# Wider stack transfers, weights spread over the plan, folding later, and a second expert bank at the end

## The chip, the cores and the metric

The kernel runs on one core of one Trainium2 chip. The metric is the device time of one launch in microseconds; lower is better. All times of the profile below are counted from the start of the profiled span.

## The reference

Four layers are applied one after the other to x of 8 batches, 512 positions and 128 features, each as x = x + layernorm(layer(layernorm(x))), all in float32:

- attention with 16 heads of 8 features, scores divided by the square root of 8, and a linear position bias: minus the distance times 0.5 to the power of the head's number; softmax, values, output projection with bias;
- a base projection plus eight low-rank experts of rank 8, weighted by a softmax router;
- an RWKV-like mixing: a learned layernorm, three mixes of each row with the row before it, products with Wk, Wv and Wr, two first-order scans along the positions, their quotient gated by a sigmoid, and Wo;
- a mixture of eight experts, hidden width 512, relu, of which the two with the largest gate count; all eight are computed and weighted by a share that is zero for six.

## The kernel before

**A plan of slots.** `make_plan` (L77) writes every step of the whole kernel with a time in "slots", sorts them, and each engine walks the sorted list and issues its own part of each step (`run_plan`, L167). So the order on every engine's queue is fixed at build time, and an engine that waits for something holds back all its later steps. There are 16 slots to a batch. Slot s of batch b carries four score events (`event`): four head tiles of pass 1 (matmul `ps<-k_stack,q_stack` of TensorE at L758, then a reduce to row maxima on VectorE at L975) and, `LAG` = 6 slots later, four of pass 2 (`ps<-q_stack,k_stack` at L771, then exp on ScalarE at L607, a multiply on GpSimd at L516, and the product with the values, `weigh`). L694 is the line of the helper `mm`, which records nearly all matmuls; L705 that of the transposes, L541 that of ScalarE's copies out of the shared PSUM bank (`from_misc`).

**Preparing a batch.** Steps at negative slots (`PREPARE`) normalise x, make q and k, and split each into three bf16 parts (high, middle, low). SyncE stores the parts to DRAM (`store_parts`, L379: 12 transfers of 64 KB) and reads them back into two stacks of 64 + 64 partitions (`stack`, L389: for each half of the heads 6 transfers of 8 rows into `q_stack` and 3 of 24, 16 and 8 rows into `k_stack`; each row is 8 KB, 192 rows a batch). `SLOTS` lists which (q part, k part) pair stands in each group of 8 rows. Pass 1 of a batch waits until all its stack transfers have landed (L752). Batch 0 is prepared before slot 0, batch 1 during batch 0's slots 0 to 10, and so on.

**Row maxima.** After each four slots of pass 1 the maxima are transposed (`max_t`, at slots 4.19, 8.19, 12.19 and 16.19 of a batch) and SyncE sends them by four small DMAs into rows of `q_stack` (`max_rows`, L405). Pass 2 of the same head group, which begins at slots 6, 10, 14 and 18, waits for them (L768).

**Weights.** `load_weights` (L549) on ScalarE waits for batch 0's stack transfers and then issues 38 DMAs in one go at slot -6: small weights, `w1` and `w2` (2 MB each). At slots 12.8 to 15.3 follow `tables` (L557, L909), eight `fold` steps (L714 and L561: a product of `w1` of one expert with a matrix that takes off the last feature's column, and its copy back), `fold_gate`, `b1_rows`, `bias_out` (the value bias folded into the output bias, L729 and L917) and `centre` (L950: the row means taken off four weights, so that the means behind them are zero).

**The chain of a batch.** Attention's output, the low-rank layer, the mixing and the gate (`CHAIN`) run at slots 23.9 to 38.4 after the batch's slot 0, so beside the scores of the next batches; the experts run from slot 40 (`MOE_AT`), two blocks of hidden width 128 a slot: `expert_up` (L833, into PSUM bank `BANK_Z`), relu on ScalarE (`hidden_block`, L659) and `expert_down` (L844, one block behind). Each `expert_up` waits for the relu of the block before it, since there is one bank. The chain's products and all the folds share one PSUM bank, `misc`: the next user waits for the last one's copy. The scores of batch 7 end at slot 133; the experts go on until slot 168.

Of the kernel before, what the change touches and what calls it, by code (L numbers as in the profile page):

```python
# [28 lines left out]
SLOTS = [(0, 0), (0, 1), (0, 2), (1, 0), (1, 1), (2, 0)]  # L29
# [8 lines left out]
RUNS = [(0, 3, 0), (3, 2, 1), (5, 1, 2)]  # L38
# [34 lines left out]
STACK_DMAS = 2 * (len(SLOTS) + len(RUNS))  # L73
STACKS_AT, STACKS_EVERY = -9.9, 0.25


def make_plan():  # L77
# [8 lines left out]
    add(-6.0, "weights", 0)  # L86
    add(12.8, "tables", 0)
    for e in range(EXPERTS):
        add(12.9 + 0.25 * e, "fold", 0, e)
    for k, name in enumerate(("fold_gate", "b1_rows", "bias_out")):  # L90
        add(14.9 + 0.1 * k, name, 0)
    add(15.3, "centre", 0)
# [41 lines left out]
def units_of(s, e):  # L134


    top, low = s, s - LAG
    up = (top // STEPS, HG * (top % STEPS) + e) if top < STEPS * BATCH else None
    down = (low // STEPS, HG * (low % STEPS) + e) if low >= 0 else None
    return up, down  # L140

# [37 lines left out]
def layer_norms_attention_lora_wkv_moe_kernel(nc, t):  # L179
    ctx = ExitStack()  # L180
    with ctx:
# [9 lines left out]
        def tiles(ap, w=D):  # L191
# [95 lines left out]

        shares = nc.dram_tensor("shares", (2, EXPERTS, SEQ), F32, kind="Internal").ap()
# [6 lines left out]
            qk_hi qk_rest1 qk_mid qk_lo parts_stored stacks_loaded  # L295
# [22 lines left out]
            (bo[:], t["bo"].partition_broadcast(P)),  # L318
# [6 lines left out]
            (w_gate[:], t["w_gate"]), (b1[:], t["b1"]), (b2[:], t["b2"]),  # L325
            (w1[:], t["w1"].rearrange("e d h -> d e h"))]
        for g in range(GROUPS):
            for half in range(2):
                to, of = DH * (HG * g + 2 * half), DH * head(g, 2 * half)
                loads += [(wo[to:to + 2 * DH, :], t["wo"][of:of + 2 * DH, :]),  # L330
                          (bv[to:to + 2 * DH, :], t["bv"][of:of + 2 * DH].rearrange("(p o) -> p o", o=1))]
        loads_w = [(w2[:], t["w2"].rearrange("e (n p) d -> p (e n) d", p=P))]
# [5 lines left out]
        def _(sp):  # L338
# [21 lines left out]

            def b1_rows_out(_):
                sp.wait_ge(S["misc_free"], use("b1_rows", 0) + 1)
                sp.dma_start(w1[P - 1:P, :, :].rearrange("p e h -> p (e h)"), b1_rows[:]).then_inc(S["b1_stored"], 16)
# [15 lines left out]
            def store_parts(b):  # L379
                if b > 0:  # L380
                    sp.wait_ge(S["stacks_loaded"], at(b, 0, STACKS))
                for part, made in enumerate(("qk_hi", "qk_mid", "qk_lo")):
                    for i in range(2):
                        sp.wait_ge(S[made], at(b, i + 1, 2))
                        for half in range(2):
                            sp.dma_start(in_rows[i][half, part].rearrange("d h n -> h d n"),  # L386
                                         qk_parts[i][HALF * half:HALF * half + HALF, part, :]).then_inc(S["parts_stored"], 16)

            def stack(b, k):  # L389
                if k == 0:  # L390
                    sp.wait_ge(S["parts_stored"], at(b, 1, 1) * 192)
                    if b >= 2:
                        sp.wait_ge(S["exp_done"], at(b - 2, UNITS, UNITS))
                half, k = k % 2, k // 2
                if k < len(SLOTS):
                    lo, n, part, i = DH * k, DH, SLOTS[k][0], 0
                    src = in_rows[0][half, part]
                else:
                    first, run, _ = RUNS[k - len(SLOTS)]
                    lo, n, i = DH * first, DH * run, 1  # L400
                    src = in_rows[1][half, 0:run].rearrange("k d h n -> (k d) h n")
                lo += HALF * half
                sp.dma_start((q_stack, k_stack)[i][lo:lo + n, b % 2, :, :], src).then_inc(S["stacks_loaded"], 16)
# [22 lines left out]
            def store(b):  # L426
# [5 lines left out]
                "first_loads": first_loads, "constants": constants, "b1_rows": b1_rows_out,  # L432
# [105 lines left out]
        def _(act):  # L538
# [10 lines left out]
            def load_weights(_):  # L549
                act.wait_ge(S["zeroed"], 1)  # L550
                act.wait_ge(S["stacks_loaded"], STACKS)
                for dst, src in loads:
                    act.dma_start(dst, src).then_inc(S["loaded"], 16)  # L553
                for dst, src in loads_w:
                    act.dma_start(dst, src).then_inc(S["loaded_w"], 16)
# [14 lines left out]
            def queries(b):  # L570
                if b == 0:
                    act.wait_ge(S["q_scale_s"], 3)
                else:
                    act.wait_ge(S["qk_lo"], at(b, 0, 2))
                    act.wait_ge(S["parts_stored"], at(b, 0, 1) * 192)
# [83 lines left out]
            def hidden_block(b, n):  # L659
# [4 lines left out]
                act.activation(hidden[:, n % 2, :], ps[:, BANK_Z, :], ACT.Relu).then_inc(S["hidden_s"], 1)  # L664
# [27 lines left out]
        def _(pe):  # L692
# [21 lines left out]
            def fold_in(b, e):  # L714
                if e == 0:
                    pe.wait_ge(S["loaded"], LOADED)
# [12 lines left out]
            def bias_out(b):  # L729
                misc_free("bias_out", b)  # L730
                pe.wait_ge(S["bv_wide_s"], 1)
                mm(misc[:, 0:D], fold[:], wo[:]).then_inc(S["misc_ready"], 1)
# [100 lines left out]
            def expert_up(b, n):  # L833
# [6 lines left out]
                if k >= 1:  # L840
                    pe.wait_ge(S["hidden_s"], k)
                mm(ps[:, BANK_Z, :], w1[:, e, m * P:(m + 1) * P], x_share[:, (EXPERTS * b + e) % 2, :]).then_inc(S["z_mm"], 1)

            def expert_down(b, n):  # L844
                if n == 0:
                    if b == 0:
                        pe.wait_ge(S["loaded_w"], LOADED_W)
                    else:
# [27 lines left out]
        def _(dve):  # L876
# [40 lines left out]
            def bias_values(b):  # L917


                dve.wait_ge(S["misc_ready"], use("b1_rows", b) + 1)  # L920
                dve.tensor_copy(fold[:], bv[:].to_broadcast([P, P])).then_inc(S["bv_wide_s"], 1)
# [271 lines left out]
```

## Time and profile before

| | us |
|---|---|
| median of 3 runs | 1116.32 (1116.22 to 1117.97) |
| profiled execution, its own time | 1116.33 |
| profiled execution, span from first to last instruction | 1114.5 |

Busy times in the profiled span: matmuls 971.3 us, VectorE 617.3, ScalarE 585.5, GpSimd 471.2. A window of the profile is a stretch of the span with each engine's busy time and instruction count; "PEclk" is TensorE's granted clock as a share of full speed, "DMA share" the mean busy share of the 16 DMA engines and "GB/s" what they moved. In a timeline row the first number is the start, the second the duration, and the bracket says how long the engine was idle just before and what ended that.

### The profile page before, as it was taken

The page shows a single profiled execution, that of the slowest core. Times are in us where ns is not written, and L with a number is a line of the kernel's source. Part 1 is how long each engine was busy: PE and PEld are TensorE (multiplying, and loading weights), DVE is VectorE, ACT ScalarE, POOL GpSimd, SP SyncE. Part 2 cuts the span into 40 slices and gives each one's busy share as a digit, 9 for nine tenths or more (in the row PEclk, how much of TensorE's full clock was granted, in tenths as well). Part 3 has the DMA queues.
Part 4 walks back from the last instruction along what each step waited for, and adds up shares of the span by engine and source line. Part 5 has one row for each costly group of instructions (what it writes and reads, how often), then busy time and mean ns, then how long its engine had stood idle before and what let it go on. Part 6 is the DMA issues. An engine that isn't in the chain of part 4 may idle for free.

```text
span 1114.5 us, 13735 instructions
## 1 busy us (share of the span) xinstructions
PE 971.3 (87%) x4085; PEld 349.4 (31%) x4085; DVE 617.3 (55%) x2063; ACT 585.5 (53%) x1133; POOL 471.2 (42%) x864
## 2 busy tenths in 40 slices
PE   2137777776999999999999999999999999989997
PEld 1011112212333343333333332334233333433332
DVE  2247557576657666766676656756676653324100
ACT  4026565445556656575566556655555556433332
POOL 3014354435454455455455445634543454331110
PEclk9998888768999999999999999999999999999999
DMA  3463022003300240015101420132001100200200
GB/s 76 84 185 68 2 55 41 10 6 84 55 29 16 70 79 29 11 44 107 32 11 44 87 53 11 39 80 55 20 1 40 34 11 14 66 20 0 67 20 10
DMA packets 40921, 49.15 MB, mean 44 GB/s; under 512 B 8333, under 2 KB 28998, under 8 KB 39302
## 3 DMA queue, kind: packets, MB, share of 16 engines
q1 hardware_dynamic: 35708, 43.54, 17.0%
q10 hardware_dynamic: 5138, 4.73, 1.5%
q8 instruction: 33, 0.54, 0.2%
q14 instruction: 42, 0.34, 0.1%
HBM read 39.18 MB, written 8.52 MB: 43 GB/s over the span
## 4 chain that ended last, share of the span: by engine, by line
PE 67%; DVE 13%; issue 5%; DMA 4%; POOL 3%; ACT 3%; SPq 3%; ACTq 2%; POOLq 0%; DVEq 0%
PE ps L694 63%; DVE biased L975 4%; PE ps L705 2%; DMA x_row<-shares 2%; ACTq L553 2%; SPq L386 1%; DVE mixed L1050 1%; DMA k_stack<-qk_parts_dram 1%; PE ps L795 1%; POOL x_share L527 1%; DVE den L1058 1%; DMA shares<-share_t 1%; PE ps L777 1%; DVE x_res L942 1%; POOL probs L516 1%
## 5 line engine op out<-in xcount | busy, mean ns | idle before, releaser
L975 DVE CUSTOM_DVE_ANT_0 biased<-ps,band 128x512 bf16<-128x512 f32 x512 | 330.7, 683 | 241.2 <-PE ps L694 240.0
L516 POOL TENSOR_TENSOR probs<-probs,near 128x128 f32<-128x128 f32 x512 | 242.8, 482 | 338.2 <-ACT probs L607 332.2
L607 ACT ACTIVATE probs<-ps 128x512 f32<-128x512 f32 x512 | 279.0, 597 | 55.8 <-PE ps L694 54.8
L664 ACT ACTIVATE hidden<-ps 128x512 f32<-128x512 f32 x256 | 152.6, 596 | 250.8 <-PE ps L694 250.4
L694 PE MATMUL ps<-hidden,w 128*128 128x512 f32 x512 | 282.1, 633 | 0.0
L694 PE MATMUL ps<-x_share,w 128*128 128x512 f32 x512 | 269.0, 607 | 3.4 <-ACT hidden L664 1.9
L694 PE MATMUL ps<-k_stack,q_stack 60*128 60x512 bf16 x512 | 172.1, 408 | 50.4 <-DMA k_stack<-qk_parts_dram 24.4
L694 PE MATMUL ps<-q_stack,k_stack 62*128 62x512 bf16 x512 | 165.1, 401 | 4.7 <-DMA q_stack<-max_parts 3.2
L694 PE MATMUL ps<-probs,v_aug 128*9 128x512 f32 x1024 | 144.7, 639 | 6.5 <-POOL probs L516 6.5
L694 PEld LDWEIGHTS ps<-hidden,w 128*128 128x128 f32 x512 | 81.3, 188 | 149.8 <-issue 100.5
L527 POOL TENSOR_TENSOR x_share<-x_row,h_t_d 128x512 f32<-128x512 f32 x64 | 81.6, 1276 | 105.1 <-DMA x_row<-shares 56.8
L694 PEld LDWEIGHTS ps<-x_share,w 128*128 128x128 f32 x512 | 87.0, 191 | 95.3 <-issue 66.5
L694 PEld LDWEIGHTS ps<-k_stack,q_stack 60*128 60x128 bf16 x512 | 32.9, 95 | 214.6 <-issue 119.1
L932 DVE BATCH_NORM_STATS2 stats_do<-normed_do 128x6 f32<-128x128 f32 x32 | 6.9, 279 | 69.6 <-ACT normed_do L541 69.6
L985 DVE TENSOR_SCALAR max_parts<-ps 16x128 bf16<-16x128 f32 x32 | 8.8, 274 | 61.3 <-PE ps L777 61.3
L975 DVE DVE_READ_ACCUMULATOR2_ANT maxima<- 128x1 f32 x512 | 41.5, 81 | 0.0
L694 PEld LDWEIGHTS ps<-q_stack,k_stack 62*128 62x128 bf16 x512 | 31.0, 95 | 17.1 <-issue 6.8
L694 PEld LDWEIGHTS ps<-probs,v_aug 128*9 128x9 f32 x1024 | 15.3, 89 | 58.2 <-issue 40.2
L495 POOL TENSOR_TENSOR qk<-qk,qk_parts 128x512 f32<-128x512 f32 x16 | 18.3, 1161 | 31.4 <-ACT qk_parts L578 28.9
L705 PE MATMUL ps<-ident,normed_a 128*128 128x128 f32 x32 | 6.5, 339 | 27.3 <-ACT normed_a L620 27.3
L1071 DVE RECIPROCAL den<-den 128x512 f32<-128x512 f32 x8 | 26.8, 3353 | 0.3
L795 PE MATMUL ps<-ident,heads_t 128*128 128x128 f32 x128 | 20.1, 281 | 5.3 <-ACT heads_t L615 5.3
(211 smaller groups left out, 913.8 us busy)
## 6 DMA issues: line engine op xcount, KB each, us to landing
x_row<-shares SPq DMA_DIRECT2D x64, 256.0 KB, 3.9
qk_parts_dram<-qk_parts SPq DMA_DIRECT2D x96, 64.0 KB
q_stack<-qk_parts_dram SPq DMA_DIRECT2D x96, 64.0 KB
k_stack<-qk_parts_dram SPq DMA_DIRECT2D x16, 192.0 KB
x_in<-in_x SPq DMA_DIRECT2D x8, 256.0 KB, 3.9
k_stack<-qk_parts_dram SPq DMA_DIRECT2D x16, 128.0 KB
w<-in_w ACTq DMA_DIRECT2D x1, 2048.0 KB
q_stack<-max_parts SPq DMA_DIRECT2D x128, 2.0 KB
```

Of the source, the lines that this page charges most:

```text
L386: sp.dma_start(in_rows[i][half, part].rearrange("d h n -> h d n"), qk_parts[i][HALF * half:HALF * half + HALF, part, :]).then_inc(S["parts ...
L495: pool.tensor_tensor(qk[i][:], qk[i][:], qk_parts[i][:, 0, :], ALU.subtract).then_inc(S["qk_rest1"], 1)
L516: pool.tensor_tensor(block_, block_, near[:, head(g, r), :], ALU.mult).then_inc(S["near_done"], 1)
L527: pool.tensor_tensor(x_share[:, n % 2, :], x_row[:, n % ROW_RING, :], h_t_d[:, b % 2, :], ALU.mult).then_inc(S["x_share_s"], 1)
L553: act.dma_start(dst, src).then_inc(S["loaded"], 16)
L607: act.activation(probs[:, step % 2, r, :], ps[:, BANK_EXP[v % 2], :], ACT.Exp, scale=SLOPES[head(step // NT, r)]).then_inc(S["exp_done"], 1)
L664: act.activation(hidden[:, n % 2, :], ps[:, BANK_Z, :], ACT.Relu).then_inc(S["hidden_s"], 1)
L694: return pe.matmul(out, lhs, rhs, start=start, stop=stop, skip_group_check=True, **kw)
L705: last = pe.transpose(misc[:, i * P:(i + 1) * P], src(i), ident[:])
L795: last = pe.transpose(misc[:, i * P:(i + 1) * P], heads_t[:, i * P:(i + 1) * P], ident[:])
L975: dve.tensor_tensor_reduce(biased[:, u % 2, :], ps[:, BANK_MAX[u % 2], :], band[:, (NT - 1 - i) * P:(NT - 1 - i) * P + SEQ], 1.0, LOWEST, ...
L1071: dve.reciprocal(den[:], den[:]).then_inc(S["winv_s"], 1)
```

## The change

- `stack`: the 18 transfers of a batch become 12, each of 16 rows (128 KB). `SLOTS` and the places of the parts in DRAM (`PLACES`) are reordered, so that the two q parts of a transfer lie side by side in DRAM. For k, two of three transfers read one part twice (`to_broadcast` with 2 outermost, stride 0), and the third reads two parts that don't touch. The first 8 transfers wait for the high and middle parts only, the last 4 for the low ones (`low_stored`). They are spaced 0.4 slots apart instead of 0.25.
- Weights: 30 small DMAs on ScalarE are now steps of their own, one every 0.2 slots from slot -1.9. `w1` and `w2` go to SyncE as 16 DMAs of 256 KB, one every 0.5 slots from slot 4.5. `wo` is loaded once more in its original order into the still unused `moe_t`, and `bv` once.
- `tables` move from slot 12.8 to 19.85, `bias_out` from 15.1 to 19.9 and `centre` from 15.3 to 20.3. The eight folds move from 12.9 to 14.65 to slots 24.75 to 31.75, one a slot, `fold_gate` to 32.75 and `b1_rows` to 33.75.
- Experts: from block 190 on (slot 135, when pass 1 no longer uses its banks) `expert_up` alternates between `BANK_Z` and `BANK_MAX[0]`, and waits for the relu of the block before the last.

The diff, cut to its core (left out are the semaphore names, ScalarE's waits for the stored parts, which follow `low_stored`, and the registration of the new steps):

```diff
@@ -26,7 +26,7 @@
-SLOTS = [(0, 0), (0, 1), (0, 2), (1, 0), (1, 1), (2, 0)]
+SLOTS = [(0, 0), (1, 0), (0, 1), (1, 1), (2, 0), (0, 2)]
 BIAS_ROW = DH * len(SLOTS)
...
@@ -35,7 +35,7 @@
-RUNS = [(0, 3, 0), (3, 2, 1), (5, 1, 2)]
+PLACES = [(1, 2, 0), (0, 1, 2)]
 SLOPES = [0.5 ** h for h in range(HEADS)]
...
@@ -70,8 +70,9 @@
     (56.36, "expert_sum"), (57.1, "yt"), (57.4, "stats_do"), (57.9, "res_d")]
-STACK_DMAS = 2 * (len(SLOTS) + len(RUNS))
-STACKS_AT, STACKS_EVERY = -9.9, 0.25
+WEIGHT_DMAS = 30
+STACK_DMAS = 2 * len(SLOTS)
+STACKS_AT, STACKS_EVERY = -9.9, 0.4
...
@@ -83,13 +84,17 @@
     add(-29.0, "constants", 0)
-    add(-6.0, "weights", 0)
-    add(12.8, "tables", 0)
+    for k in range(WEIGHT_DMAS):
+        add(0.2 * k - 1.9, "weights", 0, k)
+    for k in range(2 * EXPERTS):
+        add(0.5 * k + 4.5, "expert_weights", 0, k)
+    add(19.85, "tables", 0)
+    add(19.9, "bias_out", 0)
+    add(20.3, "centre", 0)
     for e in range(EXPERTS):
-        add(12.9 + 0.25 * e, "fold", 0, e)
-    for k, name in enumerate(("fold_gate", "b1_rows", "bias_out")):
-        add(14.9 + 0.1 * k, name, 0)
-    add(15.3, "centre", 0)
+        add(24.75 + e, "fold", 0, e)
+    for k, name in enumerate(("fold_gate", "b1_rows")):
+        add(32.75 + k, name, 0)
     for b in range(BATCH):
...
@@ -138,6 +143,19 @@
     return up, down
+def bank_of_block(k):
+    late = k // 2 + MOE_AT > STEPS * BATCH + LAG
+    return (BANK_Z, BANK_MAX[0])[k % 2] if late else BANK_Z
+def blocks_before(k):
+    return k - 1 if bank_of_block(k) != bank_of_block(k - 1) else k
...
@@ -315,21 +335,21 @@
         loads = [
-            (bo[:], t["bo"].partition_broadcast(P)),
+            (bv[:], t["bv"].rearrange("(p o) -> p o", o=1)), (wo_plain, t["wo"]), (bo[:], t["bo"].partition_broadcast(P)),
             (w_rm[:, 0:LORA_E], t["route_w"]), (w_rm[:, LORA_E:], t["lora_a"]),
...
             (wkk[:], t["wkk"]), (wkv_[:], t["wkv"]), (wkr[:], t["wkr"]), (wko[:], t["wko"]),
-            (w_gate[:], t["w_gate"]), (b1[:], t["b1"]), (b2[:], t["b2"]),
-            (w1[:], t["w1"].rearrange("e d h -> d e h"))]
+            (w_gate[:], t["w_gate"]), (b1[:], t["b1"]), (b2[:], t["b2"])]
         for g in range(GROUPS):
                 to, of = DH * (HG * g + 2 * half), DH * head(g, 2 * half)
-                loads += [(wo[to:to + 2 * DH, :], t["wo"][of:of + 2 * DH, :]),
-                          (bv[to:to + 2 * DH, :], t["bv"][of:of + 2 * DH].rearrange("(p o) -> p o", o=1))]
-        loads_w = [(w2[:], t["w2"].rearrange("e (n p) d -> p (e n) d", p=P))]
+                loads += [(wo[to:to + 2 * DH, :], t["wo"][of:of + 2 * DH, :])]
+        loads_w = [(w1[:, e, :], t["w1"][e]) for e in range(EXPERTS)]
+        loads_w += [(w2[:, HB * e:HB * e + HB, :], t["w2"][e].rearrange("(n p) d -> p n d", p=P)) for e in range(EXPERTS)]
+        assert len(loads) == WEIGHT_DMAS
         LOADED_PRE, LOADED_BIAS, LOADED, LOADED_W = (16 * len(x) for x in (loads_pre, loads_bias, loads, loads_w))
...
@@ -358,6 +378,10 @@
+            def expert_weights(_, k):
+                dst, src = loads_w[k]
+                sp.dma_start(dst, src).then_inc(S["loaded_w"], 16)
             def b1_rows_out(_):
...
@@ -383,24 +407,28 @@
                         for half in range(2):
-                            sp.dma_start(in_rows[i][half, part].rearrange("d h n -> h d n"),
-                                         qk_parts[i][HALF * half:HALF * half + HALF, part, :]).then_inc(S["parts_stored"], 16)
+                            sp.dma_start(in_rows[i][half, PLACES[i][part]].rearrange("d h n -> h d n"),
+                                         qk_parts[i][HALF * half:HALF * half + HALF, part, :]
+                                         ).then_inc(S["low_stored" if part == 2 else "parts_stored"], 16)
             def stack(b, k):
+                two, i, half = k // 4, k // 2 % 2, k % 2
                 if k == 0:
-                    sp.wait_ge(S["parts_stored"], at(b, 1, 1) * 192)
+                    sp.wait_ge(S["parts_stored"], at(b, 1, 1) * 128)
                     if b >= 2:
                         sp.wait_ge(S["exp_done"], at(b - 2, UNITS, UNITS))
-                half, k = k % 2, k // 2
-                if k < len(SLOTS):
-                    lo, n, part, i = DH * k, DH, SLOTS[k][0], 0
-                    src = in_rows[0][half, part]
+                if two == 2 and i == 0 and half == 0:
+                    sp.wait_ge(S["low_stored"], at(b, 1, 1) * 64)
+                first, second = (PLACES[i][SLOTS[2 * two + m][i]] for m in range(2))
+                if first == second:
+                    src = in_rows[i][half, first].unsqueeze(0).to_broadcast([2, DH, PAIRS, SEQ])
                 else:
-                    first, run, _ = RUNS[k - len(SLOTS)]
-                    lo, n, i = DH * first, DH * run, 1
-                    src = in_rows[1][half, 0:run].rearrange("k d h n -> (k d) h n")
-                lo += HALF * half
-                sp.dma_start((q_stack, k_stack)[i][lo:lo + n, b % 2, :, :], src).then_inc(S["stacks_loaded"], 16)
+                    src = in_rows[i][half, first:second + 1:second - first]
+                lo = HALF * half + 2 * DH * two
+                sp.dma_start((q_stack, k_stack)[i][lo:lo + 2 * DH, b % 2, :, :].rearrange("r h n -> r (h n)"),
+                             src.rearrange("m d h n -> m d (h n)")).then_inc(S["stacks_loaded"], 16)
...
@@ -546,13 +574,12 @@
-            def load_weights(_):
-                act.wait_ge(S["zeroed"], 1)
-                act.wait_ge(S["stacks_loaded"], STACKS)
-                for dst, src in loads:
-                    act.dma_start(dst, src).then_inc(S["loaded"], 16)
-                for dst, src in loads_w:
-                    act.dma_start(dst, src).then_inc(S["loaded_w"], 16)
+            def load_weights(_, k):
+                if k == 0:
+                    act.wait_ge(S["zeroed"], 1)
+                    act.wait_ge(S["stacks_loaded"], STACKS)
+                dst, src = loads[k]
+                act.dma_start(dst, src).then_inc(S["loaded"], 16)
...
@@ -661,7 +689,7 @@
                 act.wait_ge(S["z_mm"], k + 1)
-                act.activation(hidden[:, n % 2, :], ps[:, BANK_Z, :], ACT.Relu).then_inc(S["hidden_s"], 1)
+                act.activation(hidden[:, n % 2, :], ps[:, bank_of_block(k), :], ACT.Relu).then_inc(S["hidden_s"], 1)
...
@@ -713,7 +741,7 @@
                 if e == 0:
-                    pe.wait_ge(S["loaded"], LOADED)
+                    pe.wait_ge(S["loaded_w"], LOADED_W)
                     pe.wait_ge(S["fold_s"], 1)
...
@@ -728,8 +756,9 @@
                 misc_free("bias_out", b)
+                pe.wait_ge(S["loaded"], LOADED)
                 pe.wait_ge(S["bv_wide_s"], 1)
-                mm(misc[:, 0:D], fold[:], wo[:]).then_inc(S["misc_ready"], 1)
+                mm(misc[:, 0:D], col_f[:], wo_plain).then_inc(S["misc_ready"], 1)
...
@@ -838,14 +867,12 @@
                 if k >= 1:
-                    pe.wait_ge(S["hidden_s"], k)
-                mm(ps[:, BANK_Z, :], w1[:, e, m * P:(m + 1) * P], x_share[:, (EXPERTS * b + e) % 2, :]).then_inc(S["z_mm"], 1)
+                    pe.wait_ge(S["hidden_s"], blocks_before(k))
+                mm(ps[:, bank_of_block(k), :], w1[:, e, m * P:(m + 1) * P], x_share[:, (EXPERTS * b + e) % 2, :]).then_inc(S["z_mm"], 1)
                 if n == 0:
-                    if b == 0:
-                        pe.wait_ge(S["loaded_w"], LOADED_W)
-                    else:
+                    if b > 0:
                         pe.wait_ge(S["y_s"], at(b, 0, 1))
...
@@ -917,8 +944,7 @@
-                dve.wait_ge(S["misc_ready"], use("b1_rows", b) + 1)
-                dve.tensor_copy(fold[:], bv[:].to_broadcast([P, P])).then_inc(S["bv_wide_s"], 1)
+                dve.tensor_copy(col_f[:], bv[:].to_broadcast([P, P])).then_inc(S["bv_wide_s"], 1)
                 dve.wait_ge(S["misc_ready"], use("bias_out", b) + 1)
...
```

## Rows read from the trace of the kernel before

**Rows 1.** The page: busy time, share of the span, instructions of each engine.
```profile
PE 971.3 (87%) x4085; PEld 349.4 (31%) x4085; DVE 617.3 (55%) x2063; ACT 585.5 (53%) x1133; POOL 471.2 (42%) x864
```
**Rows 2.** Windows: stretch, length, busy time and instructions of each engine, PEclk, DMA share, GB/s.
```profile
171.90:241.70 69.80, 49.27 (x232) 16.40 (x232) 49.26 (x157) 33.09 (x65) 28.62 (x62) 0.76 0.10 19
241.70:950.00 708.30, 684.82 (x3064) 248.93 (x3065) 453.71 (x1514) 424.74 (x829) 353.77 (x644) 0.99 0.18 42
```
**Rows 3.** The chain that ended last, in order of time: start, length, what.
```profile
27.02 2.22 DMA qk_parts_dram<-qk_parts
...
35.26 11.27 DMA k_stack<-qk_parts_dram
...
46.61 0.40 ACTq L553
...
66.26 1.66 ACT normed_a L620 x4
...
74.57 0.64 ACT qk_parts L583
...
83.47 1.67 DMA q_stack<-max_parts
...
128.97 0.79 DVE sums L955 x4
...
131.19 0.29 DVE centre L963
```
**Rows 4.** SyncE's timeline: issues of the transfers.
```profile
29.26 4.00 SPq L403 DMA_DIRECT2D q_stack<-qk_parts_dram  x12
33.30 2.24 SPq L403 DMA_DIRECT2D k_stack<-qk_parts_dram  x6
...
73.37 7.95 SPq L386 DMA_DIRECT2D qk_parts_dram<-qk_parts  x12
```
**Rows 5.** Windows again: first 8-row transfer, many, stores of 8 heads, `w1` and `w2`.
```profile
30.15:30.48 0.33, 0.00 (x0) 0.00 (x0) 0.00 (x0) 0.00 (x0) 0.00 (x0) 1.00 0.51 199
...
86.00:90.50 4.50, 4.06 (x17) 0.89 (x19) 3.98 (x13) 3.88 (x8) 2.84 (x7) 0.50 0.52 87
...
22.50:28.00 5.50, 0.00 (x0) 0.00 (x0) 0.00 (x0) 0.64 (x2) 1.72 (x2) 1.00 0.39 106
...
69.00:74.00 5.00, 4.22 (x11) 1.09 (x10) 2.62 (x8) 2.15 (x4) 0.63 (x1) 1.00 1.06 292
```
**Rows 6.** Timeline: the work of batch 1's preparation behind the weights.
```profile
69.76 1.97 PE L694 MATMUL ps<-h_t_a,wq 128*128 128x512 f32 x2
...
71.86 0.78 ACT L541 ACTIVATE qk<-ps,bq_scaled,q_scale 128x512 f32<-128x512 f32 x1 [2.15 <-PE ps L694]
```
**Rows 7.** Windows of line L975 alone (two instructions an event): VectorE busy, PEclk, DMA.
```profile
92.80:106.10 13.30, 10.28 (x32) 1.00 0.46 76
106.10:134.15 28.05, 10.36 (x32) 0.98 0.04 11
```
**Rows 8.** TensorE's timeline: a fold, two rows of slots 26 to 30, a wait at the end.
```profile
110.76 1.13 PE L694 MATMUL ps<-w,fold 128*128 128x512 f32 x2 [0.69 <-ACT w L541]
...
188.46 1.89 PE L694 MATMUL ps<-w_rm,h_t_b 128*128 128x16 f32 x8
...
205.50 0.39 PE L694 MATMUL ps<-k_stack,q_stack 60*128 60x512 bf16 x1 [1.39 <-DVE maxima L975]
...
1042.08 1.13 PE L694 MATMUL ps<-x_share,w 128*128 128x512 f32 x2 [1.48 <-POOL x_share L527]
```
**Rows 9.** Timelines of TensorE and ScalarE: one block at the end, one in the middle.
```profile
1072.18 1.13 PE L694 MATMUL ps<-x_share,w 128*128 128x512 f32 x2
...
1071.53 0.60 ACT L664 ACTIVATE hidden<-ps 128x512 f32<-128x512 f32 x1 [1.28 <-PE ps L694]
...
633.10 1.02 PE L694 MATMUL ps<-x_share,w 128*128 128x512 f32 x2
633.96 0.27 PE L694 MATMUL ps<-centre,moe_t 128*128 128x128 f32 x1
```

More of the change, by code:

```diff
@@ L286, in layer_norms_attention_lora_wkv_moe_kernel @@
         moe_t = sb("moe_t", [P, SEQ])
+        wo_plain = moe_t[:, 0:D]
         shares = nc.dram_tensor("shares", (2, EXPERTS, SEQ), F32, kind="Internal").ap()
@@ L294, in layer_norms_attention_lora_wkv_moe_kernel @@
             td_done tables_s fold_s bv_wide_s b1_stored sums_s centred_s centre_s bo_sum_s bo_centred_s
-            qk_hi qk_rest1 qk_mid qk_lo parts_stored stacks_loaded
+            qk_hi qk_rest1 qk_mid qk_lo parts_stored low_stored stacks_loaded
             misc_ready misc_free s1_ready s1_used s2_ready exp_done near_done max_hi_s mrow pv_done heads_t_s inv_s
@@ L431, in _ @@
             run_plan({
-                "first_loads": first_loads, "constants": constants, "b1_rows": b1_rows_out,
+                "first_loads": first_loads, "constants": constants, "expert_weights": expert_weights, "b1_rows": b1_rows_out,
                 "load_x": load_x, "load_skip": load_skip, "store_parts": store_parts, "stack": stack,
@@ L574, in queries @@
                     act.wait_ge(S["qk_lo"], at(b, 0, 2))
-                    act.wait_ge(S["parts_stored"], at(b, 0, 1) * 192)
+                    act.wait_ge(S["parts_stored"], at(b, 0, 1) * 128)
+                    act.wait_ge(S["low_stored"], at(b, 0, 1) * 64)
                 from_misc("q_mm", b, qk[0][:], kind=ACT.Identity, bias=bq_scaled[:], scale=q_scale[:])
```

## The prediction

> **What bounds the kernel now.** I read the page's engine totals first: TensorE is busy for 87% of the span, no other engine for more than 55% [rows 1]. The windows then show where the other 13% are. Between 241.7 and 950 us TensorE is busy for 684.82 of 708.30 us; between 171.9 and 241.7 us, the first chain, only for 49.27 of 69.80 [rows 2]. So the middle, some 700 us, is matmuls end to end, and the change leaves those alone. What it can win lies before 242 us and after 950. The chain in order of time shows the start: SyncE stores the parts of batch 0, waits 2.22 us for the last to land, and then the chain hangs for 11.27 us on the last stack transfer, which lands at 46.53; from there ScalarE issues weights until 66.26, when batch 1's normalisation can begin; its high k part is ready at 75.21, and the first row maxima land at 85.14 [rows 3].
>
> The profiled execution took 1116.33 us around a span of 1114.5; the median of the runs is 1116.32, so changes of the span are subtracted from 1116.3 directly.
>
> **1. Stack transfers of batch 0.** Before, 18 issues begin at 29.26, after the wait of 2.22 us [rows 3, 4]. Now the first 8 don't wait for the low parts, so issuing begins when the last store has been issued, near 27.65 (1.6 us earlier). First data came 0.9 us after the first issue. So the new transfers start near 28.55.
> How long do they last? The first 8-row transfer of 8 KB rows had a DMA share of 0.51 at 199 GB/s: 0.51 x 16 engines = 8 at work, at 24.3 rows a us, or 0.34 us a row. In the long run 8-row transfers show 0.52 and 87 GB/s: again 8 engines, 10.6 rows a us, 0.78 us a row. Stores with 8 heads outermost keep the share at 0.39, `w1` and `w2` with 128 partitions outermost at 1.06 [rows 5]. I read this so: the outermost count of a transfer decides how many engines share it, and eight at once are slowed by something common. Before, the first engines carried 12 + 2 x (2 + 1 + 1) = 20 rows in series, or more if the 24 rows went by eight: 20 x 0.78 = 15.6 us, and the trace has 46.5 - 30.15 = 16.4.
> After: the 6 q transfers read 16 adjacent rows, one row an engine, 0.34 to 0.78 us each; I take 0.6, 3.6 us in all. The 6 k transfers have 16 rows at the destination and 2 outermost at the source. No row shows such a pair. Low end: 16 engines, 6 x 0.78 = 4.7 us, and the stacks land at 28.55 + 12 x 0.78 = 37.9, 8.6 us earlier. High end: two engines with 8 rows each in series at 0.78, 48 x 0.78 = 37.4, 23 us later than now. I take two engines, each at the 0.34 of a lone transfer, since two cannot crowd each other as eight do: 48 x 0.34 = 16.3. Landing at 28.55 + 3.6 + 16.3 = 48.4: **+1.9 us**, with -8.6 and +23 kept for the range.
> The Trainium skill, page "DMA: Bandwidth & Descriptors", section "Rules for kernel authors", says that a leading zero-stride broadcast of c copies confines the whole DMA to at most c engines; by it the sum is the one taken here, without it 10.5 us less at this step. The shares of 0.5 and 1.06 agree with the rule for 8 and 128; the case of 2 no row shows.
>
> **2. Weights on ScalarE.** From 46.61 to 66.26 ScalarE issues 38 DMAs: 0.48 us each with the 1.04 us for the last one [rows 3]. Of the 30 new ones, 15 stand ahead of batch 1's normalisation (slots -1.9 to 0.9): 7.3 us, so it starts 12.4 us earlier after the landing. But 5 more stand before the copy of the transpose (slot 1.9), 3 before that of q (2.6) and 1 before that of k: normalisation ends at +9.0 us after the landing, 2.4 us of issues, copy until 12.0, q's product and copies (1.97 and 0.78 us, and 0.6 for the bf16 part [rows 6]) until 15.5, k's high part at 17.5 instead of 75.21 - 46.53 = 28.7. That is 11.2 us; the last five issues delay the middle part by 0.7. **-10.5 us** (12.4 if the issues hide, 9 if they don't). What follows is as late as now: 12 stores at 0.66 us [rows 4] before the row maxima.
>
> **3. Folds leave slots 12 to 16.** Line L975 does 16 events in 13.30 us before them and 16 in 28.05 with them [rows 7]; each fold holds the shared bank for 1.13 us of matmul and 0.69 of copy [rows 8]. **-14.8 us.**
> `tables`, `bias_out` and `centre` take their VectorE time along to slots 19.85 to 20.3, where VectorE sets the pace: `centre` is 128.97 to 131.48, 2.5 us [rows 3]; the tables and the bias together a like amount, two of 128x512 or eight of 128x128 with two hops to TensorE. **+5.0 us** (2.5 if half hides in waits).
> The folds now stand in batch 0's chain, one a slot. In most of these slots TensorE waits for VectorE for 1.39 us per slot [rows 8] and a fold of 1.13 disappears in it. Three don't: at 26.75 it stands between the transpose and the router's product, at 27.75 ahead of `outer_t`, at 31.75 ahead of `wkv_k`. There TensorE runs back to back, partly at the lower level of its clock, 1.2 GHz: the eight small products take 1.89 [rows 8], PEclk is 0.76 over the stretch [rows 2]. A fold at half clock is 2.1 us, twice, and 1.3 at the third: **+5.5 us** (0 if TensorE idles there once the rest has moved, 14.6 if all eight cost the full 1.82).
>
> **4. SyncE's queue in batch 0.** `w1` and `w2` now go out at slots 4.5 to 12, among batch 1's stack transfers and ahead of the maxima of slots 8.19 and 12.19. SyncE issues without waiting, so the data pile up on the DMA engines. A 256 KB piece takes 0.26 MB / 292 GB/s = 0.9 us at most [rows 5], 0.8 with the faster ones. On the engines that carry k: 8 x 0.8 + 4 x 0.6 + 2 x 8 x 0.34 = 14.2 us from about 75.4, done at 90.5, as slot 10 begins: no stall. Then 8 x 0.8 + 2 x 0.6 + 4 x 8 x 0.34 = 18.5 us, done at 109; the maxima of slot 12.19 come after these and pass 2 wants them at slot 14, by the old pace near 104. **+4 us** (0 with 16 engines; with 0.78 a row 7 + 18 more). Before, this queue had 9 transfers in front of the maxima and 1.67 us for their landing [rows 3]. In later batches these transfers have five slots of 7 us and stay hidden.
>
> **5. Second expert bank.** At the end a block takes 0.60 + 1.28 = 1.88 us, the relu and ScalarE's wait for TensorE, which is the loop product, relu, product on one bank; four passes without a wait take 2 x 0.86 = 1.71 [rows 9]. With two banks the relu lies beside `expert_down` and TensorE is late next, at 1.71. The 32 blocks after 1042 give 32 x 0.17 = 5.4 us; of the 34 between 950 and 1042 about ten, since a wait such as the 1.48 us for `x_share` [rows 8] takes back what blocks ahead of it gain. **-7 us** (-4 to -10).
>
> Sum: 1.9 - 10.5 - 14.8 + 5.0 + 5.5 + 4 - 7 = -15.9. **1100.4 us.**
>
> **Rivals.**
> A. *k transfers spread over 16 engines.* Step 1 becomes -8.6 and step 4 0: 1100.4 - 10.5 - 4 = 1086. For it: the destination has 16 rows outermost, and the loads of 128 rows use all the engines. Against it: the stores have 64 partitions outermost on one side and 8 heads on the other, and stay below half, so the smaller side decides [rows 5].
> B. *Slower: few engines at the crowded price.* The place is `stack`, the price is per 8 KB row on the two engines of a k transfer, p. Step 1 is then 48p - 14.4, step 4 48p - 12 or so, the rest -21.8: about 96p - 48, which turns positive from p = 0.50. At the 0.78 of [rows 5] it is +27: 1143. If q transfers too go by two engines, at 0.34, batch 0 lands at 28.55 + 32.6 = 61.2 (+14.6) and step 4 costs 4 + 48 x 0.34 - 3.6 = 17: +10, 1126. Against it: lone rows took 0.34. For it: every long stretch shows 0.78.
> C. *The early gains are spent in the chain.* All folds cost 1.82 and the maxima wait twice: +9 and +3 on the forecast, 1112. For it: TensorE's clock is low there; against: the 1.39 us waits.
>
> **How the numbers follow.** Forecast 48%, own range 1093 to 1107; A 25%; C 11%; B 13%, of which two thirds end above 1118; the change doing nothing by cancellation 3%. A measurement of this kernel tells about 0.2%, 2.2 us, from none. Range for 8 in 10: 1083 to 1115, which leaves out B's greater part. Faster 0.84 (forecast, A, C), same 0.04, slower 0.12.
>
> **What would show it.** Step 1: landing of batch 0's stacks (TensorE's first `k_stack,q_stack`) near 48.4 against 46.67, a DMA share near 0.13 for stretches of it; 38 would be A, 55 or later B. Step 2: batch 1's high k part 17.5 us after that. Step 3: 16 L975 events in 13.3 us before slot 16, and slots 24 to 34 longer by 5. Step 4: a wait of TensorE for `max_parts` DMAs near slot 14. Step 5: relus 1.71 apart at the end. The forecast is wrong if the stacks land after 55 or the folds lengthen the chain by over 12.

## The result and the profile after

The changed kernel takes 1106.21 us (median of 7 runs, 1102.55 to 1110.88) against 1116.39 for the kernel before (7 runs): a ratio of 0.9907, 95% interval 0.9886 to 0.9927. In a second set the same kernel gave 0.9902 (0.9884 to 0.9920). The profiled execution took 1108.82 us around a span of 1107.0, so it is 2.6 us above the median.

I read the two traces by the start of each slot: slot s starts with the 4s-th `biased` event (L975 before, L1001 after). Worked out from these starts:

| start of | before | after | after is ahead by | added in the stretch |
|---|---|---|---|---|
| landing of batch 0's stacks | 46.5 | 50.7 | -4.2 | +4.2 |
| slot 8 | 92.9 | 86.1 | 6.8 | -11.0 |
| slot 12 | 106.2 | 106.3 | -0.1 | +6.9 |
| slot 16 | 134.2 | 126.1 | 8.1 | -8.2 |
| slot 22 | 161.2 | 158.6 | 2.6 | +5.5 |
| slot 34 | 241.7 | 235.7 | 6.0 | -3.4 |
| slot 127 | 904.8 | 900.9 | 3.9 | +2.1 |
| last relu of the experts | 1103.6 | 1096.1 | 7.5 | -3.6 |

By the trace the change gains 7.5 us of span instead of the forecast's 15.9, and parts of the sum missed in both directions. The page of after: matmuls are still 87% of the span, as in [rows 1].

```profile
PE 966.4 (87%) x4085; PEld 353.2 (32%) x4085; DVE 619.9 (56%) x2063; ACT 585.2 (53%) x1132; POOL 471.1 (43%) x864
```

The chain that ended last, of after (start, length, what), has these long pieces before slot 16, among others. The first and the third answer to the 11.27 and the 1.67 us of [rows 3]; between 86.22 and 112.29 the chain runs through SyncE's issues alone.

```profile
33.72 16.98 DMA k_stack<-qk_parts_dram
...
92.84 5.87 SPq L430
...
112.34 4.65 DMA q_stack<-max_parts
```

The first is the k transfers of batch 0. The second is the longest of these *issues*: SyncE, which the prediction took to pass on without waiting. The third is the row maxima that stood behind it. Windows of after (columns as in [rows 2]): batch 0's transfers early and late; slots 10 to 12 and 12 to 16; most of batch 0's chain; a stretch among the last experts.

```profile
28.50:36.50 8.00, 0.00 (x0) 0.00 (x0) 0.00 (x0) 0.00 (x0) 0.00 (x0) 1.00 0.60 134
...
38.80:50.00 11.20, 0.00 (x0) 0.00 (x0) 0.00 (x0) 0.00 (x0) 0.00 (x0) 1.00 0.13 53
...
92.40:106.30 13.90, 8.20 (x40) 1.83 (x40) 6.26 (x21) 5.08 (x10) 3.88 (x9) 0.75 0.48 122
106.30:126.10 19.80, 12.92 (x69) 2.59 (x69) 11.36 (x38) 9.52 (x18) 7.27 (x16) 0.83 0.21 64
158.60:219.10 60.50, 47.27 (x251) 15.87 (x249) 39.90 (x143) 35.59 (x68) 26.63 (x58) 0.92 0.10 29
970.00:980.00 10.00, 10.00 (x26) 5.30 (x25) 1.58 (x8) 2.78 (x6) 1.27 (x1) 0.66 0.09 34
```

For 11 us a share of 0.13 is two engines of 16, and 53 GB/s is 6.5 rows of 8 KB a us: 0.32 us a row. In the first 8 us 9.6 engines move 16.4 rows a us, 0.59 us a row. From 92.4 to 126.1 TensorE is busy for 21.1 of 33.7 us, the others for less. SyncE's timeline (start, duration, line, transfers) says why.

```profile
86.22 2.71 SPq L438 DMA_DIRECT2D q_stack<-max_parts  x4
88.98 0.45 SPq L383 DMA_DIRECT2D w<-in_w  x1
...
92.84 5.87 SPq L430 DMA_DIRECT2D q_stack<-qk_parts_dram  x1
98.76 0.63 SPq L383 DMA_DIRECT2D w<-in_w  x1
...
101.42 2.95 SPq L430 DMA_DIRECT2D k_stack<-qk_parts_dram  x1
104.41 4.52 SPq L383 DMA_DIRECT2D w<-in_w  x3
108.98 3.98 SPq L438 DMA_DIRECT2D q_stack<-max_parts  x4
```

And TensorE's timeline of the same kernel, the three rows that waited for the maxima:

```profile
78.19 0.61 PE L722 MATMUL ps<-q_stack,k_stack 62*128 62x512 bf16 x2 [1.55 <-DMA q_stack<-max_parts]
...
97.38 0.61 PE L722 MATMUL ps<-q_stack,k_stack 62*128 62x512 bf16 x2 [5.04 <-DMA q_stack<-max_parts]
...
117.04 0.61 PE L722 MATMUL ps<-q_stack,k_stack 62*128 62x512 bf16 x2 [4.63 <-DMA q_stack<-max_parts]
```

Most transfers take some 0.45 us to issue; the one at 92.84 takes 5.87. The maxima of slot 8.19 are issued in time, at 86.22, and still land late: TensorE can go on only at 97.38. Those of slot 12.19 are issued from 108.98 on, 2.7 us after the slot began, behind the stalled issues in the timeline, and land at 116.99. TensorE waits 11.2 us in three places.

### The profile page after: what moved, and what is told of

It is laid out like the page before. It is cut to its first block, busy times and chain, and to the rows that moved or that the text cites. A ratio compares the mean times of both kernels' runs of the same rounds, so it can differ in the third digit from the quotient of the medians.

```text
span 1107.0 us, 13701 instructions
## 1 busy us (share of the span) xinstructions
PE 966.4 (87%) x4085; PEld 353.2 (32%) x4085; DVE 619.9 (56%) x2063; ACT 585.2 (53%) x1132; POOL 471.1 (43%) x864
## 4 chain that ended last, share of the span: by engine, by line
PE 66%; DVE 12%; DMA 5%; issue 4%; SPq 4%; ACT 3%; POOL 3%; ACTq 1%; POOLq 0%; DVEq 0%
PE ps L722 62%; DVE biased L1001 4%; DMA x_row<-shares 2%; PE ps L733 2%; SPq L430 2%; DMA k_stack<-qk_parts_dram 2%; PE ps L824 1%; DVE mixed L1076 1%; POOL x_share L555 1%; DMA shares<-share_t 1%; SPq L410 1%; ACTq L582 1%; DVE den L1084 1%; SPq L438 1%; DVE x_res L968 1%
## 5 line engine op out<-in xcount | busy, mean ns | idle before, releaser
L1001 DVE CUSTOM_DVE_ANT_0 biased<-ps,band 128x512 bf16<-128x512 f32 x512 | 330.9, 684 | 233.3 <-PE ps L722 231.9
L722 PE MATMUL ps<-x_share,w 128*128 128x512 f32 x512 | 265.2, 600 | 1.9 <-POOL x_share L555 1.9
L722 PE MATMUL ps<-q_stack,k_stack 62*128 62x512 bf16 x512 | 164.4, 400 | 13.9 <-DMA q_stack<-max_parts 11.2
L555 POOL TENSOR_TENSOR x_share<-x_row,h_t_d 128x512 f32<-128x512 f32 x64 | 81.6, 1276 | 106.2 <-DMA x_row<-shares 58.3
L722 PEld LDWEIGHTS ps<-x_share,w 128*128 128x128 f32 x512 | 91.1, 192 | 82.3 <-issue 79.1
L1001 DVE DVE_READ_ACCUMULATOR2_ANT maxima<- 128x1 f32 x512 | 41.7, 81 | 0.0
L722 PEld LDWEIGHTS ps<-q_stack,k_stack 62*128 62x128 bf16 x512 | 31.0, 94 | 27.7 <-DMA q_stack<-max_parts 12.3
L722 PEld LDWEIGHTS ps<-probs,v_aug 128*9 128x9 f32 x1024 | 15.3, 89 | 63.1 <-issue 38.3
L648 ACT ACTIVATE normed_a<-x_in,shift_a,rstd_a 128x128 f32<-128x128 f32 x32 | 13.2, 483 | 39.4 <-issue 35.1
L1097 DVE RECIPROCAL den<-den 128x512 f32<-128x512 f32 x8 | 26.8, 3353 | 0.3
```

The lines of the kernel that those rows point to most:

```text
L555: pool.tensor_tensor(x_share[:, n % 2, :], x_row[:, n % ROW_RING, :], h_t_d[:, b % 2, :], ALU.mult).then_inc(S["x_share_s"], 1)
L648: last = act.activation(normed[n][:, i, :], src[:, i, :], ACT.Identity, bias=shift[n][:, i:i + 1], scale=scale[:, i:i + 1])
L722: return pe.matmul(out, lhs, rhs, start=start, stop=stop, skip_group_check=True, **kw)
L1001: dve.tensor_tensor_reduce(biased[:, u % 2, :], ps[:, BANK_MAX[u % 2], :], band[:, (NT - 1 - i) * P:(NT - 1 - i) * P + SEQ], 1.0, LOWEST, ...
L1097: dve.reciprocal(den[:], den[:]).then_inc(S["winv_s"], 1)
```

## The experiments

All ratios below are to the kernel before, 5 rounds each, intervals at 95%; differences between two kernels are differences of ratios times 1117 us, and uncertain by some 3 us. For the changed kernel I take the ratio of the same set, or 0.9905, the mean of its two sets, where there is none. "Slots 8 to 16" of an undisturbed kernel take 26.4 us; the changed kernel takes 40.0 (86.1 to 126.1).

**The expert weights out of the way.** The plan's line for `w1` and `w2` alone is moved:

```
-    add(0.5 * k + 4.5, "expert_weights", 0, k)
+    add(0.5 * k + 12.3, "expert_weights", 0, k)
```

> The changed kernel with the 16 transfers of w1 and w2 at slots 12.3 to 19.8 instead of 4.5 to 12. Theory 1 (the k transfers run on two engines; they and the expert weights together fill the queues, and SyncE's own issues stall behind them, so that the row maxima go out late): the stretch from slot 8 to slot 16, 40.0 us, loses about 10 of its 13.4 us of stall; 8 to 12 us under the changed kernel. Rival (the k transfers alone fill the queues, the weights only lie beside them): at most 3 us less. The landing of batch 0's stacks stays near 50.8 us in both.

Measured: 1089.70 us, 0.9756 (0.9734 to 0.9779), 16 us below the changed kernel. The two stretches of four slots are whole again:

```profile
86.20:99.50 13.30, 11.07 (x79) 3.25 (x77) 11.22 (x38) 10.03 (x19) 7.28 (x16) 1.00 0.19 51
99.50:112.60 13.10, 10.04 (x69) 2.21 (x69) 10.99 (x37) 9.44 (x18) 7.29 (x16) 1.00 0.61 196
```

TensorE waits for no transfer of maxima there. The second window moves 196 GB/s, most of it `w1` and `w2`, beside the same work at full pace, so it isn't the bytes that hurt, but what stands behind them. The gain is larger than I expected. In the traces it is 13.5 us at slot 16, and 11.9 of span against the second trace of the changed kernel (below).

**More engines for k.** Each k transfer is cut into two of 8 rows, whose source has 8 rows outermost instead of 2 (the count that the semaphore is awaited for, 6 transfers more, is left out here):

```
+                if i == 1:
+                    for m, part in enumerate((first, second)):
+                        lo = HALF * half + 2 * DH * two + DH * m
+                        sp.dma_start(k_stack[lo:lo + DH, b % 2, :, :], in_rows[1][half, part]).then_inc(...)
+                    return
```

> The changed kernel with each k transfer split into two of 8 rows, one a part (12 instead of 6 for k, 18 in all), q as before. Theory 1 (2 outermost at the source means two engines): batch 0's stacks land near 28.55 + 6 x 0.6 + 12 x 0.78 = 41.5 us, 9 us earlier than the 50.8 of the changed kernel, and the stalls near slots 10 and 14 shrink by at least 8 us: 15 to 20 us under the changed kernel. Rival (reading the same DRAM rows twice is what is slow, not the shape): landing stays at 48 to 51 us, and the time within 3 us.

Measured: 1096.23 us, 0.9820 (0.9797 to 0.9844), 9 us below the changed kernel. TensorE's first score comes at 47.55 instead of 50.83: 3.3 us, not the 9 that I had expected. Thirteen engines early and eight late (shares of 0.82 and 0.49) move no more than 132 and 65 GB/s:

```profile
28.50:36.50 8.00, 0.00 (x0) 0.00 (x0) 0.00 (x0) 0.00 (x0) 0.00 (x0) 1.00 0.82 132
38.80:46.80 8.00, 0.00 (x0) 0.00 (x0) 0.00 (x0) 0.00 (x0) 0.00 (x0) 1.00 0.49 65
```

65 GB/s on 7.8 engines is 0.99 us a row: against 0.32 with two engines, three times the time a row for 1.2 times the flow. The number of engines decides little here; something else limits the flow. The rival, that reading the same DRAM rows twice is what is slow, isn't refuted: its landing, 48 to 51, is nearer than mine, and no run reads each row once. Only its time, within 3 us of the changed kernel, is clearly off. The other part of the gain is the stall, 7.8 us shorter but not gone (slots 8 to 16: 32.2 us), with SyncE's issues at 92.59 and 95.89 still drawn out:

```profile
92.59 3.26 SPq L428 DMA_DIRECT2D k_stack<-qk_parts_dram  x2
95.89 3.41 SPq L383 DMA_DIRECT2D w<-in_w  x3
```

**Both edits.**

> Both edits: k in 8-row transfers, and w1 and w2 at slots 12.3 to 19.8. Theory 1: stacks at 41.5 us, no wait of TensorE for row maxima over 2 us between slots 8 and 16; 9 us from the landing and 13 from the stalls: about 22 us under the changed kernel, 1084 to 1088. Rival (the two stalls have one cause, the weights, and the shape of k costs only at the landing): the same as the split of k alone plus at most 2 us.

Measured: 1086.20 us, 0.9721 (0.9698 to 0.9744). With the stall gone, the cut of k adds 3.9 us to the first edit by the ratios, as much as the 3.3 us of the landing within the uncertainty. The two profiled executions end within 0.3 us of each other (spans of 1090.3 and 1090.0), so that the earlier landing is kept to the end isn't shown.

**The changed kernel again**, in the same set:

> The changed kernel again, beside the next three on the same chip. Both theories: about 10 us under the kernel before (1106 to 1108), stacks of batch 0 landing near 50.8 us, waits of TensorE for the row maxima of about 5 us each near slots 10 and 14.

Measured: 1105.82 us. The slots start within 2.5 us of those of the first trace up to slot 34, but not at the end: 970 to 980 us ran at a granted clock of 0.93 instead of 0.66, and its last relu is 12.6 us ahead of before instead of 7.5.

**One expert bank.**

```
-    return (BANK_Z, BANK_MAX[0])[k % 2] if late else BANK_Z
+    return BANK_Z
```

> The changed kernel with one edit undone: all expert blocks, the last ones too, use the one bank. Theory (the second bank shortens a block at the end from 1.88 to 1.72 us or less): 7 us slower than the changed kernel, 1113 us, a ratio of 0.996 to the kernel before; blocks after the 202nd 1.88 us apart. Rival (the gain is lost to a lower TensorE clock in the same stretch, as in the profile in which blocks 196 to 202 lost 2.9 us): 0 to 3 us slower, 1106 to 1109.

Measured: 1114.02 us, 0.9983 (0.9970 to 0.9995), 8.7 us slower. ScalarE's relus at the end, first of the changed kernel, then of this one:

```profile
1077.21 0.60 ACT L692 ACTIVATE hidden<-ps 128x512 f32<-128x512 f32 x1 [1.12 <-PE ps L722]
1078.93 0.60 ACT L692 ACTIVATE hidden<-ps 128x512 f32<-128x512 f32 x1 [1.12 <-PE ps L722]
```

```profile
1076.99 0.60 ACT L692 ACTIVATE hidden<-ps 128x512 f32<-128x512 f32 x1 [1.27 <-PE ps L722]
1078.86 0.60 ACT L692 ACTIVATE hidden<-ps 128x512 f32<-128x512 f32 x1 [1.28 <-PE ps L722]
```

1.72 us apart against 1.87. From the relu of block 226 (counted from 0) to the last it is 50.7 us with two banks, 55.5 with one.

**No folds.** The eight folds of the chain are left out:

```
-    for e in range(EXPERTS):
-        add(24.75 + e, "fold", 0, e)
```

> The changed kernel without the eight folds of batch 0 (that part of the computation is left out: w1 is used without the row means taken out of it). The prediction priced them at 5.5 us in the chain of slots 24 to 32: by that, 1100.5 us, and slots 22 to 34 take 5.5 us less than the changed kernel's 77.1. Theory after the result (the folds fill time in which TensorE waits anyway, and a granted clock of 0.92 instead of 0.79 came with the steadier work): 1105 to 1107, slots 22 to 34 within 1.5 us of 77.1.

Measured: 1101.59 us, 0.9860 (0.9839 to 0.9880), 5 us below the changed kernel. Slots 22 to 34 take 76.0 us, but the changed kernel takes 77.1 in one trace and 75.1 in the other, so this stretch of one trace can't price them; the times say some 5 us. A second pair stands further below.

**The stacks as before**, with `w1` and `w2` at slot 12.3: `SLOTS`, `RUNS` and the 18 transfers of the kernel before.

> The changed kernel with w1 and w2 fetched from slot 12.3 on (as in the run that did so, 1089.7 us) and the stacks written as in the kernel before: 18 transfers, q by 8 rows, k by 24, 16 and 8. Theory 1 (the 16-row stacks land 4.2 us later in batch 0 and nothing else depends on them): slot 0 at 47.4 instead of 51.7, no stall at slots 8 to 16, 1085.5 us. Rival 2 (18 issues instead of 12 ahead of the row maxima bring the stall back): slots 8 to 16 4 us or more longer than 26.6, 1089 to 1093. Rival 3 (the stacks of the later batches also cost 0.2 to 0.5 us a batch with 16 rows): 1 to 3 us below theory 1, 1083 to 1084.5.

Measured: 1087.08 us, 0.9738 (0.9712 to 0.9764): 2 us below the kernel with the 12 new transfers, less than the uncertainty. There was no stall, so rival 2 is out. Its first score came at 49.64, although the transfers are those that let it begin at 46.67 before: the landing differs by 3 us between programs with the same transfers.

**The expert weights from another queue.** The same 16 transfers at the same slots, issued by ScalarE (the step moves to ScalarE's part of the plan):

```
-                sp.dma_start(dst, src).then_inc(S["loaded_w"], 16)
+                act.dma_start(dst, src).then_inc(S["loaded_w"], 16)
```

> The changed kernel with the 16 transfers of w1 and w2 at the same slots, 4.5 to 12, but issued by ScalarE instead of SyncE. Theory 1 (what held up the row maxima is SyncE's own issuing, stalled behind w1 and w2 in a full queue): the stall of slots 8 to 16 falls from 13.4 us over the kernel before to under 3, 1093 to 1097 us. Rival 2 (the bytes of w1 and w2 in the 16 DMA engines hold the small transfers up, whichever queue they came by): slots 8 to 16 still 10 us longer, 1102 to 1108. Rival 3 (ScalarE's issuing stalls in its turn, and with it the exponentials): over 1108.

Measured: 1101.65 us, 0.9859 (0.9839 to 0.9879), 5 us below the changed kernel: between the forecasts. SyncE is free, and TensorE waits 0.4 us for transfers of maxima. But slots 8 to 16 still take 34.2 us, since now ScalarE's issues stall and its work with them:

```profile
96.38 4.66 ACTq L575 DMA_DIRECT2D w<-in_w  x1
101.14 0.60 ACT L635 ACTIVATE probs<-ps 128x512 f32<-128x512 f32 x1 [4.17 <-issue]
101.19 1.65 ACTq L575 DMA_DIRECT2D w<-in_w  x1
...
102.94 3.71 ACTq L575 DMA_DIRECT2D w<-in_w  x1
```

So theory 1 and rival 3 each had a part: what held up the maxima was `w1` and `w2` ahead of them in SyncE's own queue, since the same bytes from the other queue don't; and the stall of an issue goes with the transfers to the engine that has them.

**The 30 weights in one go** at slot -1.9:

```
-        add(0.2 * k - 1.9, "weights", 0, k)
+        add(-1.9, "weights", 0, k)
```

> The changed kernel with its 30 weight transfers issued in one go at slot -1.9 instead of one by one in slots -1.9 to 3.9; w1 and w2 stay where the change has them. Theory 1 (the pieces gave 10.5 us in slots 0 to 4, as the difference of the two traces says, because a block of 30 issues holds ScalarE): store_parts of batch 1 comes about 10 us later, 1114 to 1118 us. Rival 2 (part of the block's cost is taken back, since the row maxima of slots 8 to 16 wait on SyncE's queue and the stacks start later with less slack): 3 to 6 us slower than the changed kernel, 1109 to 1112. Rival 3 (the gain came from w1 and w2 leaving the block, not from cutting it up): within 3 us of 1106.

Measured: 1113.23 us, 0.9969 (0.9952 to 0.9986), 7 us slower. The stores of batch 1's parts begin at 72.55 against 65.39. Against the kernel before, the stores begin 12.1 us earlier after the landing (14.7 us behind it instead of 26.8); of these, 7.2 come from cutting the block up and the rest from its being shorter. None of the 7.2 was taken back: theory 1, a little below its band.

**Later still**: both edits, and `w1` and `w2` at `0.4 * k + 16.3`.

> The version with w1 and w2 late and the k transfers by 8 rows (1086.2 us), with w1 and w2 later still: slots 16.3 to 22.3 instead of 12.3 to 19.8. Theory 1 (once they stand behind the stacks of batch 1 nothing waits for them): within 2 us of it, 1084.5 to 1088. Rival 2 (there they share SyncE's queue and the DMA engines with batch 1's parts and with batch 2's stacks and row maxima, as at slots 4.5 to 12): slots 16 to 24 longer by 3 us or more than 40.7, 1089 to 1093.

Measured: 1083.73 us, 0.9713 (0.9695 to 0.9732). It is the fastest version that computes everything, 21 us below the changed kernel and 32 below the one before; against both edits alone (1086.20) the gain is no more than the uncertainty. Two windows, slots 12 to 16 and 16 to 24:

```profile
94.50:107.60 13.10, 10.04 (x69) 2.21 (x69) 10.99 (x37) 9.46 (x18) 7.28 (x16) 1.00 0.08 23
107.60:147.20 39.60, 27.42 (x154) 6.73 (x152) 28.61 (x98) 25.13 (x48) 20.56 (x40) 0.91 0.56 153
```

The 153 GB/s of the second cost nothing (40.7 us before the move).

**That version without the folds:**

> The version with w1 and w2 at slots 16.3 to 22.3 (1083.7 us), without the eight folds (that part of the computation is left out: w1 keeps its row means). A second price for the folds in the chain, since the first run gave 4.7 us by time but only about 1 us in slots 22 to 34 of its profile. The prediction's term: 5.5 us, 1078.2. Rival (they fill time in which TensorE waits): 0 to 2 us, 1081.5 to 1084, slots 22 to 34 within 1.5 us of 77.1.

Measured: 1082.75 us, 0.9691 (0.9669 to 0.9713), 2.5 us below. Its trace says more, 73.1 us for slots 22 to 34 against 77.1, and its span is 7.0 us shorter.

```profile
138.70:211.80 73.10, 51.13 (x278) 16.17 (x276) 55.22 (x175) 38.79 (x76) 32.27 (x70) 0.86 0.17 35
```

With the first pair the folds cost 5.0 and 2.5 us by time, each give or take 3.

**That version with the stacks as before:**

> The version with w1 and w2 at slots 16.3 to 22.3 (1083.7 us; q in pairs of 16 rows, k by 8 rows, 18 transfers), but with the stacks written as in the kernel before (q by 8 rows, k by 24, 16 and 8, also 18 transfers). Theory (the form of the stacks is worth nothing that the end of the run shows; the landing of batch 0 varies by 2 to 3 us between profiles of the same transfers): within 2 us, 1082 to 1086. Rival (rows shared by more engines land earlier, and that start is kept to the end): 2 to 4 us slower, 1086 to 1088, slot 0 at 49 or later instead of 46.7.

Measured: 1085.06 us, 0.9705 (0.9684 to 0.9725), the same within 1 us; the start of slot 0 is at 47.2, against 46.7.

## Why the prediction was right or wrong

Faster, as forecast, but by 10 us instead of 16. Two of its terms missed badly, step 4 by 9.6 us and the chain by 8.9 the other way; that the time still fell into the forecast's own range, 1093 to 1107, is luck in that these errors nearly cancelled.

*Step 1, stacks of batch 0 (+1.9): +4.2.* The mechanism is there: a share of 0.13 and 0.32 us a row in the long part, the forecast's 0.34. What was mis-sized is the part before. I had put the q rows (3.6 us) first and k at the lone price after them. In fact k and q are issued in turn and ran together from the start, in the stretch where a row took 0.59 us on the mean of the engines at work: beyond the 16.3 us for the k rows the landing took 5.9 us, not 3.6. Rivals A and B are out: the landing was at 50.7, not 38 or after 55. The Trainium skill, page "DMA: Bandwidth & Descriptors", section "Why a DMA increments its semaphore by 16 and not by 1", says that a transfer goes to the largest number of engines, up to 16, that divides the outermost counts of both its sides; for the case of 2 the trace now agrees, with its 0.13. It doesn't follow that more engines are the remedy: eight of them landed the same bytes only 3.3 us earlier. The later landing itself is in every trace: TensorE's first score comes between 50.6 and 51.0 us in the seven traces of programs with the new stacks, and at 46.67, 49.64 and 46.46 in the three with the old ones. But the runs with the old stacks end within 2 us of the others, so at the end the term can't be told from nothing.

*Step 2, weights (-10.5): right.* Batch 1's normalisation starts 7.5 us after the landing (7.3 forecast), its high k part is ready at 68.17, 17.5 after the landing (17.5). Put back in one go, the block costs 7.2 us at the stores.

*Step 3, folds leave slots 12 to 16 (-14.8) and `tables` to `centre` go to slot 20 (+5.0): right.* With nothing else in the way those four slots take 13.1 us, against 28.0 before, and slots 16 to 22 became 5.5 us longer. In the changed kernel the gain is hidden under the stall of step 4.

*Step 3, folds in the chain (+5.5): not seen in the trace.* Slots 22 to 34 became 3.4 us shorter. Left out, the folds are worth 5.0 and 2.5 us by time, which holds the term within its uncertainty; so something else hid them, most likely the granted clock, though no run changes the clock alone. It was 0.77 over slots 22 to 34 before, 0.89 after and 0.93 in the second trace, with 80.5, 77.1 and 75.1 us:

```profile
161.20:241.70 80.50, 57.37 (x276) 18.42 (x276) 55.47 (x176) 38.90 (x75) 32.27 (x70) 0.77 0.13 24
```

```profile
158.60:235.70 77.10, 57.87 (x294) 18.64 (x292) 55.16 (x175) 43.46 (x84) 32.23 (x70) 0.89 0.08 24
```

In the run with `w1` and `w2` at slot 12.3 it was 0.82, with 79.5 us, and over all eleven traces with the folds moved the stretch takes 75.1 to 79.9. First that run's window, then the one of the changed kernel without the folds:

```profile
145.80:225.30 79.50, 62.25 (x294) 18.83 (x292) 55.34 (x176) 43.50 (x85) 33.20 (x70) 0.82 0.08 22
```

```profile
160.30:236.30 76.00, 54.48 (x278) 16.59 (x276) 55.38 (x176) 39.17 (x77) 32.27 (x70) 0.81 0.08 24
```

At nearly the same clock the 16 matmuls of the folds make 3.5 us of span and 7.8 of busy time. What the step left out is that the clock of such a stretch differs from run to run of one program (0.89 and 0.93), and more between programs. Why it was granted higher here is open. The step also read one row for many: in the trace of before, waits for VectorE of 1.2 us or more stand in four of the eight slots that take a fold (24, 25, 29 and 30), not in most.

*Step 4, SyncE's queue (+4): this step failed.* It was 13.6 (slots 8 to 16: 40.0 us against 26.4 without it). The queue drained later than the sum said: the data ahead of the maxima of slot 8.19 were to be through at 90.5, and TensorE got these maxima at 97.38, after a wait of 5.04 us; for those of slot 12.19 the times are 109 and 116.99. The premise "SyncE issues without waiting" was wrong too: the issues themselves stall, up to 5.87 us each, and what stands behind them isn't even on its way. How much the stall of the issues costs on SyncE beyond the slow drain no run separates; on ScalarE it has a price of its own, 7.8 us in slots 8 to 16 with no wait for maxima over 0.4. Moving `w1` and `w2` removed all of it.

*Step 5, second bank (-7): right.* 1.72 us a block, and 8.7 us, give or take 3, when it is undone. In the first trace only 3.6 us of it is seen, since blocks 196 to 202 fell in a stretch with a granted clock of 0.66; in the second it is 6.9.

With step 4 at 13.6 and step 1 at 4.2 the prediction's own sum is -4.0, 1112; the chain, at -3.4 instead of +5.5, takes back 8.9; the middle (+2.1) and the end (3.4 short) of this trace give 5.5 away again, which is the 7.5 of the span. Rival C, 1112, had the maxima wait twice, which they do, but expected the chain to be dearer.

## What to carry to other kernels

A transfer that isn't urgent has a price even where its bytes would fit: everything queued behind it on the issuing engine waits for its issue, and an issue that cost some 0.45 us elsewhere cost up to 5.87 here. Put bulk loads behind the last urgent small transfer (here 16 us for one number in a plan), and look at the durations of the issue rows, not only at the DMA share.
When the sum is made, follow each queue in both senses: when the data are through, and when the engine can issue the next one.
Where TensorE's clock is between its two levels, price an added matmul over several runs; a stretch of one trace moves by more than the term.

## What the runs showed of the hardware

- One issue can take 5.87 us on SyncE and 4.66 on ScalarE, ten times its usual 0.45, with a DMA share of 0.48 and 0.51 in the stretches around them (92.4 to 106.3 and 86.8 to 105.6 us): issues stall although half of the engines' time is unused.
- 8 KB rows of a DRAM-to-SBUF transfer took 0.32 us each on two engines, 0.59 on 9.6, 0.99 on 7.8; the flow was 53, 134 and 65 GB/s. The time of a row isn't set by the number of engines alone. What sets it no run here tells.
- With the same 18 transfers TensorE's first score came at 46.67 us in one program and at 49.64 in another; in the four with k by 8 rows and the same code up to there it came between 45.98 and 47.69.
